# Third layer of a graph network with an expert stage: matrix splits, one norm and two statistics at other places in the queues

## The chip, the cores and the metric

One Trainium2 chip, eight cores. Each core runs the same program on one of eight graphs; the cores exchange nothing. The time is the device time of the slowest core in microseconds (us), and less is better. The engines of a core are TensorE (PE in the profile; its weight loads are PEld), VectorE (DVE), ScalarE (ACT), GpSimd (POOL) and SyncE (SP, which here only starts DMAs).

## What is computed

For each of eight graphs, `x` has 1024 rows of 256 and `adj` is a 0/1 matrix of 1024 x 1024. Layer norm of `x`, then three layers of graph attention, added to `x`; then again a layer norm, the expert stage, and a second addition:

```python
for l in range(3):                       # the graph network
    scores = leaky_relu(si + sj + b, 0.2), masked by adj or the diagonal
    agg = softmax(scores) @ x
    h = layernorm(x + agg) * g1 + beta1
    x = layernorm(h + gelu(h @ W1 + b1) @ W2 + b2) * g2 + beta2
# the last stage
normed = layernorm(xf) * ln_g + ln_b
x_attn = normed @ attn_w.T + attn_b + xf
y = gelu(x_attn @ fc1.T + fc1_b) @ fc2.T + fc2_b      # one expert for each half of the rows
out = gelu(y @ next_w.T + next_b)
```

W1 is 256 x 1024, W2 is 1024 x 256, `attn_w` and `next_w` are 256 x 256.

## The kernel before, in words

**Halves, units and tiles.** The 1024 rows are two halves (A and B) of 512 rows, and a half is four row tiles of 128 (`r` 0 to 3). A unit is one half in one layer; the third layer has units 4 (A) and 5 (B). After the layers come the two halves of the last stage, units 6 and 7. The inner width of 1024 is worked through as eight inner tiles of 128 (`k` 0 to 7).

**Split precision.** The big products run in 16 bits with both factors split into a high part (rounded, made by ACT) and a low part (what is left, made by DVE), and three products are summed: high by high, low by high, high by low. The weights of the layers and of the experts come in chunks, and each is split by `split_high` (ACT, line 1126) and `split_low` (DVE, line 677). The two square matrices of the last stage, `attn_w` (m = 0) and `next_w` (m = 1), are split by `square_high_part(m)` (ACT, line 1129) and `square_low(m)` (DVE, line 757). PE waits for the first in `attention` (line 1467) and for the second in `last_product` (line 1504).

**Queues.** Nothing is scheduled at run time: each engine has one list, in the order in which its function in the kernel writes it, and semaphores join the lists. An engine whose next instruction waits does nothing else meanwhile.

**Inner tiles of a half.** For each `k` PE makes six products (`hidden`, line 1420) into one of four banks; ACT applies gelu in place (line 1103) and writes the high part (line 1109), one tile behind; DVE writes the low part (`hidden_low`, line 668), which frees the bank. So PE's tile k waits for DVE's low part of tile k - 4 (line 1413). Behind the eight tiles PE makes the sums of row tiles 0 and 1 (`sums`, line 1444, 48 products in the order below), and then those of row tiles 2 and 3, 24 products each:

```python
FIRST_TWO = ((0, 0, KH - 2), (1, 0, KH - 4), (0, KH - 2, KH), (1, KH - 4, KH))    # row tile, from k, to k
```

For each row tile DVE adds the sum to `h` (`second_sum`, line 700) and takes its statistics (`second_stats`, lines 717 and 721); POOL makes 1/sqrt(variance + eps) by a power (`second_power`, lines 345, 346, 363); ACT normalises (`second_norm`, line 1012); and POOL applies scale and offset (`affine`, lines 404 and 409, in the third layer with the sum with `x`).

**Third layer, where the last stage begins early.** While PE works on B's inner tiles, the rows of half A go through the front of the last stage. Per row tile: `front_stats` (DVE, lines 534 and 535) on the affine's result, a power (POOL), `front_first` (DVE, line 744: the layer norm between the network and the last stage, and its statistics in 534 and 535), a power and a shift (POOL, 346 and 371), and `front_second` (the last stage's own norm: ACT for half 0, DVE for half 1). When all four are there PE turns them (`front_turn`, line 1460), between the sums of row tiles 1 and 2 of half B; ACT moves the results (`front_moves`, lines 1140, 1143, 1148), DVE makes low parts (`turned_norm_low`, line 763), and PE multiplies by `attn_w` (line 1475).

POOL's list in this stretch, which the diff does not touch, is, for the row tiles r of half A: `second_power` 0 and 1, `affine` 0, `second_power` 2, `affine` 1, `second_power` 3, `affine` 2, front power of `front_stats` 0, `affine` 3, and then

```python
for kind, r in ((2, 1), (3, 0), (3, 1), (2, 2), (2, 3), (3, 2), (3, 3)):    # 2: for front_first, 3: for front_second
```

DVE in `last_b2` (lines 685 and 688) prepares `h` of half B, between the second sums of half A.

Of the kernel before, what the change touches and what calls it, by code (L numbers as in the profile page):

```python
# [35 lines left out]
def adj_ffn_kernel(nc, x, adj, attn_rows, attn_b, w1, w2, bias1, b2_rows, rows, norm_cols, ffn_cols, out_cols,  # L36
# [3 lines left out]
    L = attn_rows.shape[0]  # L40
# [4 lines left out]
    UR = 4  # L45
# [10 lines left out]
    with ExitStack() as ctx:  # L56
# [452 lines left out]
        def _(dve):  # L509
# [245 lines left out]
            def square_low(m):  # L755
                dve.wait_ge(square_high, m + 1)
                dve.scalar_tensor_tensor(square16[:, m, 1], SQUARES[m][:], W_SCALE, square16[:, m, 0], ALU.mult, ALU.subtract)\
                    .then_inc(square_split, 1)

            def turned_norm_low(f):  # L760
                for d in range(KD):
                    dve.wait_ge(front_moved, f * 3 * KD + KD + d + 1)
                    dve.scalar_tensor_tensor(n16[:, 1, d], agg[2 + d][:, 0:U], IN_SCALE, n16[:, 0, d], ALU.mult, ALU.subtract)\
                        .then_inc(nT_low, 1)

            def expert_low(f, d):
                a, b = OUT_COLS[f][0]
                dve.wait_ge(yT_ready, f * KD + d + 1)
                dve.scalar_tensor_tensor(y16[:, 1, d, a:b], y_bank[0][d][:, 0:b - a], IN_SCALE, y16[:, 0, d, a:b],
                                         ALU.mult, ALU.subtract).then_inc(y_low, 1)  # L770
# [85 lines left out]
            for l in range(L):  # L856
                A, B = HALVES * l, HALVES * l + 1
                chunks = iter(range(*splits(l)))
                if l == 0:
                    for it in range(0, UR, 2):  # L860
                        for half in range(HALVES):
                            row_max(l, half, it)
                            row_max(l, half, it + 1)
                    guard(A)
                    start_dots(0, UR, NT)
                    need(step(start_scores(0, UR, NT)))
                    columns(0, 1)
                    scores(A, 0)
                    scores(A, 1)
                    for t in range(2, NT):  # L870
                        scores(A, t)
                        if t < UR + 2:
                            for it in (UR + (t - 2) // 2 * 2, UR + (t - 2) // 2 * 2 + 1):
                                row_max(l, t % 2, it)
                        if t == UR + 1:
                            guard(B)
                    score_rows(0)
                else:
                    late = LATE_ROWS[l]
                    for it in range(UR):  # L880
                        row_max(l, 1, it)
                    guard(A)
                    row_max(l, 1, UR)
                    scores(A, UR)
                    row_max(l, 1, UR + 1)
                    scores(A, UR + 1)
                    for it in late:
                        row_max(l, 0, it)
                        if it == late[0]:
                            scores(A, UR + 2)  # L890
                        row_max(l, 1, it)
                    guard(B)
                    scores(A, UR + 3)
                for t in range(NT):
                    scores(B, t)
                if l == 0:

                    dve.wait_ge(consts_in, 6 * 16)
                    dve.tensor_scalar(norm_col[:], norm_col[:], IN_SCALE, None, ALU.mult).then_inc(cols_scaled, 1)
                first_sums(A, (0, 1))  # L900
                first_sums(A, (2, 3))
                for r in range(UR):
                    first_shift(A, r)
                first_sums(B, (0, 1))
                if l == 0:
                    split_low(next(chunks))
                    split_low(next(chunks))
                if 0 < l < L - 1:
                    split_low(next(chunks))
                first_shift(B, 0)  # L910
                first_shift(B, 1)
                for d in range(KD):
                    turned_low(A, d)
                first_sums(B, (2, 3))
                if l == 0:
                    split_low(next(chunks))
                for k in range(KH):
                    hidden_low(A, k)
                    if k < 2:
                        first_shift(B, 2 + k)  # L920
                    if l and 2 <= k < (5, 6)[l - 1]:
                        split_low(next(chunks))
                    elif l == 0 and k == 2:
                        split_low(next(chunks))
                    elif l == 0 and k in (4, 6):
                        score_rows(k // 2)
                if l + 1 == L:
                    square_low(0)
                turned_low(B, 0)
                for r in range(UR):  # L930
                    second_sum(A, r)
                    second_stats(A, r)
                    if r == 1:
                        turned_low(B, 1)
                    if l < 2 and r == 1:
                        split_low(next(chunks))
                    if l + 1 == L and r == 2:
                        square_low(1)
                    if l + 1 == L and r:
                        last_b2(((), (0,), (1,), (2, 3))[r])  # L940
                if l + 1 == L:
                    front_stats(0, 0)
                for k in range(KH):
                    hidden_low(B, k)
                    if l + 1 < L and k == 0:
                        near_scores(l)
                        columns(l + 1, 0)
                    if l + 1 == L:
                        for do, r in (((front_stats, 1),), ((front_first, 0),), ((front_first, 1), (front_stats, 2)), ((front_stats, 3),),
                                      ((front_first, 2),), ((front_first, 3),), (), ())[k]:  # L950
                            do(0, r)
                        continue
                    if k == 1:
                        split_low(next(chunks))
                    for it in ((), (), (), (0,), (1, 2), (3,), (UR,), (UR + 1,))[k]:
                        row_max(l + 1, 0, it)
                        if it == UR - 1:
                            guard_near(l + 1)
                if l + 1 < L:
                    scores(HALVES * (l + 1), 0)  # L960
                for r in range(UR):
                    second_sum(B, r)
                    second_stats(B, r)
                    if l + 1 < L and r in (0, UR - 1):
                        for t in ((1,), (), (), (2, 3))[r]:
                            scores(HALVES * (l + 1), t)
                    elif l + 1 == L and r == 3:
                        front_stats(1, 0)
                    if l + 1 == L and r == 1:
                        turned_norm_low(0)  # L970
                    if l + 1 == L and r == 2:
                        attention_out(0)
# [8 lines left out]
            chunks = iter(range(*splits(L)))  # L981
            for c in range(W1_CHUNKS):
                split_low(next(chunks))
            expert_low(0, 0)
            turned_norm_low(1)
            expert_low(0, 1)
# [12 lines left out]
        def _(act):  # L999
# [189 lines left out]
            for l in range(L):  # L1189
# [39 lines left out]
                for k in range(KH):  # L1229
                    hidden(A, k)  # L1230
                    if k in (2, 4):
                        first_norm(B, 1 + k // 2)
                if l + 1 == L:
                    square_high_part(0)
                turned(B)
                for r in range(UR):
                    if r < (2, 2, 0)[l]:
                        split_high(next(chunks))
                    if l + 1 == L and r == 0:
                        square_high_part(1)  # L1240
                    if r >= 2:
                        second_norm(A, r - 2)
                for k in range(KH):
                    hidden(B, k)
                    if l + 1 == L and k in (0, 1):
                        second_norm(A, 2 + k)
                if l + 1 < L:
                    second_norm(A, 2)
                    second_norm(A, 3)
# [18 lines left out]
                    exps(HALVES * (l + 1), UR - 1)  # L1268
                else:
                    for r in range(UR):  # L1270
                        front_second(0, r)
                    front_moves(0, 0, KD)
                    second_norm(B, 0)
# [8 lines left out]
            chunks = iter(range(*splits(L)))  # L1282
            for c in range(W1_CHUNKS):
                split_high(next(chunks))
            expert_out(0, 0)
            front_moves(1, 0, 2 * KD)
            expert_out(0, 1)
# [373 lines left out]
```

## Time and profile before

| | |
|---|---|
| median of 3 runs | 337.0 us (336.98 to 337.03) |
| the profiled execution | 337.25 us |
| its span (first to last instruction, slowest core, core 1) | 335.5 us |
| spans of the eight cores | 332.0 to 335.5 us |
| PE busy | 304.8 us, 91% |
| DVE busy | 268.5 us, 80% |
| ACT busy | 232.9 us, 69% |
| POOL busy | 205.7 us, 61% |

The span is that of the slowest core; the time of the execution is 1.75 us longer than it. "Busy" is the time in which an instruction ran on the engine, over the whole span; it says nothing of which engine sets the pace in a certain stretch. All times below are microseconds from the start of the span of core 1. A row of a timeline gives the start of a group of like instructions, how long it lasted, the engine, the line and the shapes; in brackets the idle time before it and what ended it.

### The profile page before, as it was taken

Reading aid. Unit: us, or ns where it says so; the run is one execution under the profiler, and the core shown is the slowest. Engines: PE = TensorE matmul, PEld = TensorE weight load, DVE = VectorE, ACT = ScalarE, POOL = GpSimd, SP = SyncE. Lnnn points to the kernel's source line nnn. Section 1 sums busy time; section 2 is a strip of 40 time slices with the busy share of each in tenths; the row PEclk is TensorE's granted clock in tenths of the full one; section 3 lists DMA queues with packets and bytes.
Section 4 is the critical chain, followed back from the end, with each engine's and each line's share of the span. In section 5 each row is a group of like instructions: output and inputs, shape, how many; then the busy total and the mean of one; then the engine's idle time right before and its main releaser. Section 6 shows DMA issues by size and latency. Waiting matters only on the chain.

```text
span 335.5 us, 5488 instructions; the slowest of 8 cores (332.0 to 335.5 us)
## 1 busy us (share of the span) xinstructions
PE 304.8 (91%) x1828; PEld 213.2 (64%) x1828; DVE 268.5 (80%) x713; ACT 232.9 (69%) x407; POOL 205.7 (61%) x321
## 2 busy tenths in 40 slices
PE   2367999999999889999999988999999899999996
PEld 0346888568478577846847857784683675454484
DVE  3999698898998779869899877976999867948531
ACT  2797777893688586779468858678928565857842
POOL 0517496797957569757695756979989666600000
PEclk9997999999999999999999999999999999999999
DMA  6899610420110000013111002000530000000101
GB/s 178 250 321 255 195 54 10 169 75 2 60 65 0 2 1 0 1 64 134 57 63 64 1 0 93 35 1 2 148 104 0 3 0 1 2 0 0 64 0 63
DMA packets 11437, 21.28 MB, mean 63 GB/s; under 512 B 1425, under 2 KB 8081, under 8 KB 11282
## 3 DMA queue, kind: packets, MB, share of 16 engines
q1 hardware_dynamic: 11120, 20.88, 19.7%
q8 instruction: 14, 0.23, 0.3%
q14 instruction: 13, 0.11, 0.1%
q10 hardware_dynamic: 290, 0.07, 0.1%
HBM read 19.89 MB, written 1.05 MB: 62 GB/s over the span
## 4 chain that ended last, share of the span: by engine, by line
PE 43%; DVE 23%; POOL 16%; ACT 8%; issue 8%; DMA 2%; DVEq 0%; ACTq 0%
PE agg L1380 10%; PE agg L1420 6%; PE ff L1444 5%; PE work L1420 5%; PE ff L1496 5%; POOL rstd L346 4%; DVE prob L613 3%; DVE junk L529 3%; DVE prob L668 3%; PE ff L1380 2%; DVE w2s L677 2%; POOL var_e L345 2%; PE work L1475 2%; POOL X L404 2%; PE work L1496 2%
## 5 line engine op out<-in xcount | busy, mean ns | idle before, releaser
L1380 PE MATMUL agg<-X,prob 128*128 128x257 f32 x288 | 68.8, 390 | 5.9 <-ACT prob L1059 5.9
L1444 PE MATMUL ff<-w2s,prob 128*128 128x256 f16 x576 | 64.6, 273 | 0.0
L1380 PEld LDWEIGHTS agg<-X,prob 128*128 128x128 f32 x288 | 54.2, 194 | 15.4 <-ACT prob L1059 8.4
L387 POOL TENSOR_TENSOR prob<-prob,nbr_t 128x512 f32<-128x512 f32 x43 | 51.5, 1220 | 19.8 <-DVE prob L613 19.8
L1444 PEld LDWEIGHTS ff<-w2s,prob 128*128 128x128 f16 x576 | 56.1, 98 | 7.4
L1420 PE MATMUL work<-inT,w1s 128*128 128x512 f16 x192 | 45.5, 380 | 1.5 <-DVE prob L668 0.8
L1420 PE MATMUL agg<-inT,w1s 128*128 128x512 f16 x192 | 45.3, 380 | 1.7 <-DVE prob L668 1.5
L1059 ACT ACTIVATE prob<-prob,s 128x512 f32<-128x512 f32 x48 | 33.4, 714 | 12.1 <-POOL prob L387 11.5
L1012 ACT ACTIVATE h<-h,shift,rstd 128x256 f32<-128x256 f32 x48 | 27.5, 595 | 18.9 <-POOL shift L363 14.1
L346 POOL TENSOR_TENSOR rstd<-var_e,neg_half 128x1 f32<-128x1 f32 (+1 forms) x58 | 35.2, 607 | 4.5
L345 POOL TENSOR_TENSOR var_e<-mv,eps_row 128x1 f32<-128x1 f32 (+1 forms) x58 | 15.3, 263 | 35.9 <-DVE mv L653 11.1
L1420 PEld LDWEIGHTS agg<-inT,w1s 128*128 128x128 f16 x192 | 18.0, 98 | 26.9 <-DVE prob L668 6.9
L1420 PEld LDWEIGHTS work<-inT,w1s 128*128 128x128 f16 x192 | 18.3, 98 | 24.0 <-DVE inT L664 2.1
L1103 ACT ACTIVATE work<-work,bias1s 128x512 f32<-128x512 f32 x32 | 21.3, 665 | 16.8 <-PE work L1420 16.1
L668 DVE TENSOR_TENSOR prob<-work,prob 128x512 f16<-128x512 f32 x32 | 21.8, 683 | 8.6 <-ACT prob L1109 8.6
L613 DVE SCALAR_TENSOR_TENSOR prob<-work,s,hT_rest 128x512 f32<-128x512 f32 x32 | 22.2, 742 | 3.7 <-PE work L1348 3.1
L1103 ACT ACTIVATE agg<-agg,bias1s 128x512 f32<-128x512 f32 x32 | 21.3, 664 | 5.0 <-PE agg L1420 3.7
L529 DVE CUSTOM_DVE_ANT_0 junk<-h,attn_row 128x256 bf16<-128x256 f32 x48 | 23.9, 527 | 0.3
L1380 PE MATMUL ff<-X,prob 128*128 128x257 f32 x96 | 22.7, 387 | 1.0 <-ACT prob L1059 0.9
L668 DVE TENSOR_TENSOR prob<-agg,prob 128x512 f16<-128x512 f32 x32 | 21.6, 680 | 2.3 <-ACT prob L1109 2.2
L404 POOL TENSOR_TENSOR X<-h,row_s 128x256 f32<-128x256 f32 x24 | 19.5, 813 | 5.4 <-ACT h L1012 5.4
L1380 PEld LDWEIGHTS ff<-X,prob 128*128 128x128 f32 x96 | 17.7, 190 | 5.5 <-ACT prob L1059 3.3
(171 smaller groups left out, 573.2 us busy)
## 6 DMA issues: line engine op xcount, KB each, us to landing
chunk<-in_w SPq DMA_DIRECT2D x20, 512.0 KB, 4.2
prob<-in_adj SPq DMA_DIRECT2D x8, 512.0 KB, 15.3
row_s<-in_rows SPq DMA_DIRECT2D x1, 1536.0 KB, 26.3
h<-in_x SPq DMA_DIRECT2D x2, 512.0 KB, 5.9
nbr<-in_x SPq DMA_DIRECT2D x2, 512.0 KB, 4.1
attn_row<-in_attn_rows SPq DMA_DIRECT2D x1, 512.0 KB, 27.7
out<-nbr_t SPq DMA_DIRECT2D x2, 256.0 KB, 2.1
out<-nbr_t SPq DMA_DIRECT2D x4, 128.0 KB, 1.9
```

The source lines that it names most:

```text
L346: pool.tensor_tensor(rstd[:, which, a:b], var_e[:, which, a:b], neg_half[:, a:b], ALU.pow)\
L387: pool.tensor_tensor(prob[:, 1 - half, t], prob[:, 1 - half, t], nbr_t[:, t, half * U:(half + 1) * U], ALU.subtract)\
L404: ins = pool.tensor_tensor(X[:, t, 0:D], h[:, t], row_s[:, l, 2], ALU.mult)
L529: junk_steps[slot] = step(dve.tensor_tensor_reduce(junk[:, slot, 0:n], in0, in1, 1.0, start, op0, op1, accum))
L613: dve.scalar_tensor_tensor(prob[:, 1 - half, t], bank[:, 0:U], s8[:, t:t + 1], H_row[:, half], ALU.add, ALU.max)\
L668: dve.tensor_tensor(hid[:, k, 1], hid_bank(u, k)[:, 0:U], hid[:, k, 0], ALU.subtract).then_inc(hid_low, 1)
L1012: act.activation(dst, src, ACT.Identity, scale=rstd[:, which, t:t + 1], bias=shift[:, which, t:t + 1])\
L1059: act.activation(prob[:, 1 - u % HALVES, t], prob[:, 1 - u % HALVES, t], ACT.Exp, bias=s2[:, t:t + 1])\
L1103: act.activation(bank, bank, ACT.Gelu, bias=bias1s[:, stage, k:k + 1], scale=1.0 / (W_SCALE * IN_SCALE)).then_inc(gelu_done, 1)
L1380: ins = pe.matmul(sum_bank[half][r][:, 0:D + 1], prob[:, 1 - half, t, r * P:(r + 1) * P], X[:, t, :], start=(t == 0 or bool(near) and t == ...
L1420: ins = pe.matmul(hid_bank(u, k)[:, 0:U], w1s[:, slot, i, d, k * P:(k + 1) * P], inT[:, half, j, d], start=(d == 0 and i + j == 0), stop=( ...
L1444: ins = pe.matmul(ff[r % 2][:, 0:D], hid[:, k, i, r * P:(r + 1) * P], w2s[:, slot, j, k], start=(k == 0 and i + j == 0), stop=(k == KH - 1 ...
```

## The change

On DVE, in the third layer, `square_low(0)` and `square_low(1)` leave the place between half A's and half B's inner tiles. The first now stands in front of `turned_norm_low(0)`, behind the second sums of row tiles 0 and 1 of half B; the second behind the two `split_low` in front of `expert_low(0, 0)`. On ACT the two `square_high_part` leave the same stretch; the first now stands in front of `front_second(0, 3)`, the second behind the two `split_high` in front of `expert_out(0, 0)`. The second norm of row tile 3 of half A moves on ACT from behind inner tile 1 of half B to behind inner tile 3. On DVE `front_stats` 2 moves from behind inner tile 2 to behind 3, `front_stats` 3 from 3 to 4, `front_first` 2 from 4 to 5, and `front_first` 3 from 5 to 6. No instruction is added or taken away.

```diff
@@ vector @@
-                if l + 1 == L:
-                    square_low(0)
                 turned_low(B, 0)
                 for r in range(UR):
                     second_sum(A, r)
...
-                    if l + 1 == L and r == 2:
-                        square_low(1)
                     if l + 1 == L and r:
                         last_b2(((), (0,), (1,), (2, 3))[r])
...
                     if l + 1 == L:
-                        for do, r in (((front_stats, 1),), ((front_first, 0),), ((front_first, 1), (front_stats, 2)), ((front_stats, 3),),
-                                      ((front_first, 2),), ((front_first, 3),), (), ())[k]:
+                        for do, r in (((front_stats, 1),), ((front_first, 0),), ((front_first, 1),), ((front_stats, 2),),
+                                      ((front_stats, 3),), ((front_first, 2),), ((front_first, 3),), ())[k]:
                             do(0, r)
...
                     if l + 1 == L and r == 1:
+                        square_low(0)
                         turned_norm_low(0)
...
             for c in range(W1_CHUNKS):
                 split_low(next(chunks))
+            square_low(1)
             expert_low(0, 0)
@@ scalar @@
-                if l + 1 == L:
-                    square_high_part(0)
                 turned(B)
                 for r in range(UR):
...
-                    if l + 1 == L and r == 0:
-                        square_high_part(1)
                     if r >= 2:
                         second_norm(A, r - 2)
                 for k in range(KH):
                     hidden(B, k)
-                    if l + 1 == L and k in (0, 1):
-                        second_norm(A, 2 + k)
+                    if l + 1 == L and k in (0, 3):
+                        second_norm(A, 3 if k else 2)
...
                     for r in range(UR):
+                        if r == UR - 1:
+                            square_high_part(0)
                         front_second(0, r)
...
             for c in range(W1_CHUNKS):
                 split_high(next(chunks))
+            square_high_part(1)
             expert_out(0, 0)
```

## Rows read from the trace of the kernel before

**Rows 1.** Busy time by window: window, length, then each engine's, clock, DMA.

```profile
262.70:335.50 72.80, 69.27 (x441) 43.50 (x439) 44.25 (x91) 44.71 (x78) 18.75 (x43) 0.99 0.04 15
```

**Rows 2.** The chain that ended last, 256 to 272: start, length, what.

```profile
257.73 0.64 POOL X L409
...
258.59 0.56 POOL rstd L346
...
259.17 0.42 DVE h L744
...
261.43 1.47 PE work L1420 x6
262.89 5.24 PE ff L1444 x48
```

**Rows 3.** PE's timeline: sums of A, inner tiles of B, sums of B.

```profile
239.89 10.70 PE L1444 MATMUL ff<-w2s,prob 128*128 128x256 f16 x96
250.43 1.46 PE L1420 MATMUL work<-inT,w1s 128*128 128x512 f16 x6
...
254.31 2.75 PE L1420 MATMUL work<-inT,w1s 128*128 128x512 f16 x12
257.26 1.47 PE L1420 MATMUL agg<-inT,w1s 128*128 128x512 f16 x6 [0.19 <-DVE prob L668]
259.11 1.47 PE L1420 MATMUL agg<-inT,w1s 128*128 128x512 f16 x6 [0.39 <-DVE prob L668]
...
262.73 5.40 PE L1444 MATMUL ff<-w2s,prob 128*128 128x256 f16 x48
267.97 1.04 PE L1460 MATMUL agg<-ident,h 128*128 128x128 f32 x8
```

**Rows 4.** DVE's timeline in the same stretch and at the new places.

```profile
243.37 0.82 DVE L757 SCALAR_TENSOR_TENSOR attn_row<-attn_ws,attn_row 128x512 f16<-128x512 f32 x1
...
249.10 0.66 DVE L757 SCALAR_TENSOR_TENSOR attn_row<-next_ws,attn_row 128x512 f16<-128x512 f32 x1
249.67 0.95 DVE L685 TENSOR_TENSOR h<-h,row_s 128x256 f32<-128x256 f32 x1
...
251.00 0.42 DVE L700 SCALAR_TENSOR_TENSOR h<-ff,h 128x256 f32<-128x256 f32 x1
...
256.51 0.69 DVE L668 TENSOR_TENSOR prob<-agg,prob 128x512 f16<-128x512 f32 x1 [0.48 <-ACT prob L1109]
...
260.18 0.39 DVE L534 BATCH_NORM_STATS2 stats<-X 128x6 f32<-128x256 f32 x1
...
265.56 0.68 DVE L668 TENSOR_TENSOR prob<-work,prob 128x512 f16<-128x512 f32 x1
...
272.22 1.29 DVE L763 SCALAR_TENSOR_TENSOR prob<-agg,prob 128x512 f16<-128x512 f32 x2 [2.94 <-ACT prob L1148]
...
298.65 0.69 DVE L769 SCALAR_TENSOR_TENSOR nbr_t<-ff,nbr_t 128x512 f16<-128x512 f32 x1 [2.36 <-ACT nbr_t L1159]
```

**Rows 5.** ACT's timeline: the moved norm, a gelu, high parts, the new places.

```profile
254.81 0.60 ACT L1012 ACTIVATE h<-h,shift,rstd 128x256 f32<-128x256 f32 x1 [0.42 <-POOL shift L363]
255.32 0.64 ACT L1103 ACTIVATE agg<-agg,bias1s 128x512 f32<-128x512 f32 x1
255.89 0.59 ACT L1109 ACTIVATE prob<-agg 128x512 f16<-128x512 f32 x1
256.37 0.66 ACT L1103 ACTIVATE work<-work,bias1s 128x512 f32<-128x512 f32 x1
...
266.37 0.60 ACT L1012 ACTIVATE nbr<-h,shift,rstd 128x256 f32<-128x256 f32 x1 [0.67 <-POOL shift L371]
...
297.33 0.66 ACT L1157 ACTIVATE ff<-ff,out_col 128x512 f32<-128x512 f32 x1 [4.49 <-PE ff L1496]
```

**Rows 6.** POOL's timeline: the affine beside DVE work and alone.

```profile
249.25 1.09 POOL L409 TENSOR_TENSOR X<-X,nbr 128x256 f32<-128x256 f32 x1
...
256.92 0.73 POOL L404 TENSOR_TENSOR X<-h,row_s 128x256 f32<-128x256 f32 x1
```

## The prediction, made before the changed kernel had run

> **What bounds the kernel now.** I read the windows first, then the chain of waits, then each engine's timeline over the edited stretch. Engines are written PE, DVE, ACT and POOL, times are microseconds from the start of the span, and "tile k" is one of the eight inner (hidden) tiles of the second half, B, of the third layer.
>
> The window from 262.7 to the end shows PE busy for 69.27 of 72.80 [rows 1]. From the end of B's tiles on, PE sets the pace, so what moves that moment moves the end of the span. The chain of waits says what sets that moment [rows 2]: before 262.7 it runs through POOL (the layer's affine on the fourth row tile of half A, which ends with line 409, then a power on line 346), from there into DVE (first norm of front tile 1, line 744), and by way of DVE's remainder of tile 3 (line 668) into PE's tile 7 (261.43) and the 48 products of the sums (5.24).
>
> PE's timeline shows what can be won [rows 3]. Tiles follow each other every 1.29 (three of them from 250.43 to 254.31), each ending 1.47 after its start. Tiles 5, 6 and 7 could start at 256.90, one and two tiles later. They start at 257.26, 259.11 and 261.43. The lost time is 0.36, 0.56 and 1.03, together 1.95. Each waits for a bank that DVE's line 668 frees, four tiles back. After them the sums run without a gap from 262.73 to 267.97, but only just. Their 34th product needs the remainder of tile 7. It comes up at 262.73 + 33 x 0.109 = 266.33, and DVE ends that remainder at 265.56 + 0.68 = 266.24 [rows 4]. With the hand-off of 0.06 from DVE to PE (256.51 + 0.69 = 257.20, PE starts at 257.26 [rows 3, 4]) that is 266.30. So tile 7's remainder on DVE ties with PE: a DVE that is later there stalls PE one for one, and an earlier DVE pays only together with earlier tiles.
>
> **The change, part by part.**
>
> 1. The two low splits leave the stretch before B's tiles. They took at most 0.82 (at 243.37) and 0.57 (249.10 to 249.67) of DVE [rows 4]. Little of that 1.4 reaches the tiles. The fourth second sum of half A must wait for PE's 96 products, which end at 239.89 + 10.70 = 250.59 [rows 3]; DVE now takes it at 251.00 [rows 4] and can take it at 250.62. DVE keeps 0.38.
>
> 2. The two high splits leave ACT there, a half microsecond each. ACT then stands idle for PE and POOL anyway, so this gives nothing, except that it lets item 1 happen: the turned halves come earlier too.
>
> 3. The near second norm (fourth tile of A) moves from behind tile 1 to behind tile 3 on ACT. Before, it starts at 254.81, ahead of tile 2's gelu [rows 5]. Without it, tile 2's gelu starts at PE's end of tile 2, 254.49, plus 0.03 (the hand-off from ACT to DVE, 256.48 to 256.51 [rows 4, 5]; I take it for PE to ACT too), so tile 1's high half, 0.57 behind [rows 5], starts at 255.10 and not 255.89, and ends at 255.69. DVE gets tile 1's remainder done at 255.72 + 0.69 = 256.41, and tile 5's wait on PE is gone: it starts at 256.90, 0.36 earlier.
>
> Now what is late. In the new order the norm waits for tile 3's gelu and tile 2's high half. PE ends tile 3 at 254.31 + 1.47 = 255.78 [rows 3]. Gelu 255.81, high half 0.57 later, norm 0.48 later (255.89 to 256.37 [rows 5]), end 0.60 later: 257.47. POOL's affine of this tile stands in order ahead of every power that the front needs from tile 1 on, and POOL is untouched by the diff. It started at 256.92 without a wait [rows 6]; now it starts at 257.53 (hand-off taken as 0.06), 0.61 later, though POOL itself is free from about 256.6, its own chain being 0.3 earlier. Behind it: 0.81 to line 409, 0.86 from there to the power, 0.56 for the power itself (256.92, 257.73, 258.59 [rows 2, 6]). That ended at 259.15 and ends now at 259.76. DVE's first norm of front tile 1, at 259.17 before [rows 2], cannot start before 259.78.
>
> 4. In front of that, DVE is early. The power for front tile 0 ends at about 256.6 (256.92 less the 0.3 of POOL's chain), its norm takes 1.01 (259.17 to 260.18 [rows 2, 4]), and tile 2's remainder runs from 257.64 to 258.30. PE's tile 6 starts at 258.36, 0.75 earlier. If POOL's chain gained nothing, these would be 0.3 later, and nothing behind them would change. Then DVE stands still for some 1.5 (258.2 to 259.78), and tile 3's remainder is queued behind the norm.
>
> 5. The two front statistics move one tile each. Their cost, about 0.55 each, is the same; only the order changes. Tile 3's remainder now stands directly behind the 1.01 of the norm, and takes 0.66 as the one of tile 7 does 0.68: from 260.79 to 261.45. PE's tile 7 starts at 261.51, where it was 261.43 [rows 2]. All three gains in PE are gone again at tile 7.
>
> 6. From that norm to tile 7's remainder DVE holds the same nine pieces in either order (three first norms, two statistics, four remainders). Before they took 265.56 - 259.17 = 6.39 [rows 2, 4] with no idle time. So the remainder starts at 266.17, ends at 266.85, and PE can go on at 266.91 where the tied point was 266.33. Fifteen products are left, 15 x 0.109 = 1.64: PE ends the two sums at 268.55, and it was 267.97 [rows 3]. **The sum is +0.58.**
>
> 7. The front's transposes also wait for ACT's fourth front normalisation, at 266.37 before [rows 5]. Its input comes 1.19 later, because the last first norm now stands behind tile 6: about 267.56, done at 268.16. The sums end at 268.55, so a slack of 0.4 is left (0.94 before).
>
> 8. The splits in their new places cost nothing. The first high split fills ACT's wait in front of that fourth normalisation (0.67 before [rows 5], about 1 now). The first low split, at most 0.82 long, falls into the 2.94 in which DVE waits for ACT [rows 4]. The second high split falls into ACT's 4.49 in front of 297.33 [rows 5], the second low one into DVE's 2.36 in front of 298.65 [rows 4]. If one of these covers were gone, the price would be one split, 0.5 to 0.8.
>
> No DMA, queue of SP or POOL instruction is moved. Everything behind 268 follows PE, so the 0.58 travels to the end.
>
> **The unknown.** The affine's line 409 took 0.64 in the chain [rows 2], but it took 1.09 once, at 249.25, beside DVE work on two SBUF tensors (249.10 and 249.67) [rows 4, 6]. In its new place (258.3 to 258.9) it could cost 0 to 0.45 more: an end at +0.58 or +1.03. Below, the hand-offs could be 0.03 each, an end at +0.5. I take no stretch, since DVE holds no work with two SBUF sources there: a statistics, an aggregate, a remainder that reads PSUM, then a wait.
> The Trainium skill (SBUF — State Buffer, section Who interferes with whom) says that a VectorE instruction blocks a GpSimd one that reads SBUF when both of its inputs are in SBUF, and not with one input there. By that rule there is no stretch and the sum is +0.58; by the stretched row it would be +1.03. The trace agrees at 249.25.
>
> **Against the measurements.** The profiled execution took 337.25 with a span of 335.5; the median of the three runs is 337.0, 0.25 less. I add 0.58 to the median: **337.6**. About 0.2% (0.67 us) is what a measurement of this kernel can tell from no change, so this is 0.17%, just inside.
>
> **Rivals.**
> - *The relief reaches PE (faster).* If POOL's power came before DVE asks for it (258.2), the norm would start 0.95 earlier than before, tile 7 at 259.95, its remainder would end at 265.3, and the sums at 265.36 + 1.64 = 267.0: -0.97, 336.0. For it: DVE is ahead there, and the 1.95 of stalls is real. Against it: the queue on POOL and PE's end of tile 3, which no edit moves. 12%.
> - *A tie (no change).* The affine begins earlier than I think, or the norm overtakes nothing that counts, and tile 7's remainder is 0 to 0.3 later: 337.0 to 337.3. 12%.
> - *The affine is stretched (slower).* Place: POOL at 257.5 to 259. Price: 0.45 more, +1.03, 338.0. It decides once DVE work with two SBUF inputs falls beside it, or once POOL gives up another 0.4, for then the fourth normalisation binds as well. 12%.
> - *The change does not do what it says:* excluded by the order of the queues, since every engine runs its own list in order.
>
> **How the numbers follow.** My case has 64%. It lies between +0.4 and +0.8, around +0.58, and its upper part passes 0.67: about 40 of the 64 are within 0.2%, 24 slower. With the rivals: faster 0.12, same 0.52, slower 0.36. The range 336.9 to 338.2 holds my case, the tie and most of the stretched one, and leaves out the fast rival.
>
> **What the changed profile would show.** Right: PE's tile 5 without a wait, tile 6 some 0.16 late, tile 7 a wait of nearly two, from its possible start at 259.66 to 261.5; DVE idle 1.5 in front of line 744 with POOL line 346 named; POOL line 404 waiting for ACT line 1012 for 0.9; a new wait of about 0.5 inside the 48 products for line 668; the two new places of the splits inside old idle time. Wrong: line 404 not waiting, or starting before 257.2; tile 7 starting below 261; front transposes that start later than the sums end; DVE or ACT late at 272 or 298.

## The result, and the profile after

The changed kernel takes 337.84 us (median of 18 runs), the kernel before, run beside it, 337.16 us. The ratio is 1.0018 with a 95% interval of 1.001 to 1.0026: slower by 0.18%, about 0.6 us. In a few executions, of the kernel before too (one of its 18 here, 378.80, and three of 26, 357.24 to 378.47, beside the run with the norm behind tile 4 below), some cores show a lower granted clock and take longer; the ratios leave these out.

The time was lost in one place, and the same on every core. The measure for this and for all experiments is the **stretch** from PE's first product of inner tile 0 of half B (third layer) to the first front transpose. It was 17.54 to 17.57 us on the eight cores before (250.43 to 267.97 on core 1 [rows 3]) and is 18.14 to 18.15 us now: +0.60. What lies behind the stretch is the same to a tenth: 67.4 to 67.5 us on all cores of both kernels. All rows of after are from its slowest core, core 0, whose tile 0 starts at 250.14. PE's lines have numbers lower by 3 and ACT's lower by 2 than before (1417 for 1420, 1441 for 1444, 1010 for 1012).

PE's timeline, with the wait before a group in brackets:

```profile
250.14 1.46 PE L1417 MATMUL work<-inT,w1s 128*128 128x512 f16 x6
251.43 2.75 PE L1417 MATMUL agg<-inT,w1s 128*128 128x512 f16 x12
254.02 2.75 PE L1417 MATMUL work<-inT,w1s 128*128 128x512 f16 x12
256.61 2.75 PE L1417 MATMUL agg<-inT,w1s 128*128 128x512 f16 x12
261.24 1.47 PE L1417 MATMUL work<-inT,w1s 128*128 128x512 f16 x6 [1.87 <-DVE prob L668]
262.55 3.77 PE L1441 MATMUL ff<-w2s,prob 128*128 128x256 f16 x33
266.65 1.81 PE L1441 MATMUL ff<-w2s,prob 128*128 128x256 f16 x15 [0.33 <-DVE prob L668]
268.29 1.04 PE L1457 MATMUL agg<-ident,h 128*128 128x128 f32 x8
```

The reader is to see three things beside [rows 3]. Tiles 5 and 6 are now one group without a wait: those two stalls are gone. Tile 7 waits for all of it, 1.87 by the profile. And the 48 products of the sums, one group before, are broken behind the 33rd: a new wait at the point that tied before.

The chain that ended last says who is behind tile 7:

```profile
255.52 0.66 ACT work L1101
256.18 0.52 ACT prob L1107
256.70 0.49 ACT h L1010
257.19 0.07 issue
257.26 0.74 POOL X L404
258.00 0.07 issue
258.06 0.64 POOL X L409
...
258.93 0.56 POOL rstd L346
259.49 0.03 issue
259.51 0.42 DVE h L744
...
265.93 0.67 DVE prob L668
266.60 0.05 issue
266.65 1.81 PE ff L1441 x15
```

It goes from ACT's gelu of tile 3 through a high part, the moved norm (1010), POOL's affine (404, 409) and power to DVE's first norm of front tile 1, and along DVE to the remainder of tile 7. Before, ACT was not in this part of the chain [rows 2].

ACT, POOL and DVE at the joint (a timeline row can start a little before its step in the chain, as the chain counts from the end of the piece before it):

```profile
256.58 0.60 ACT L1010 ACTIVATE h<-h,shift,rstd 128x256 f32<-128x256 f32 x1
```

```profile
257.26 0.73 POOL L404 TENSOR_TENSOR X<-h,row_s 128x256 f32<-128x256 f32 x1 [1.36 <-ACT h L1010]
258.06 0.64 POOL L409 TENSOR_TENSOR X<-X,nbr 128x256 f32<-128x256 f32 x1
```

```profile
257.04 0.66 DVE L668 TENSOR_TENSOR prob<-agg,prob 128x512 f16<-128x512 f32 x1
259.51 0.41 DVE L744 TENSOR_SCALAR h<-X,mv,rstd 128x256 f32<-128x256 f32 x1 [1.82 <-POOL rstd L346]
```

And the fourth front normalisation and the splits at their new places, first ACT, then DVE:

```profile
265.77 0.60 ACT L1010 ACTIVATE nbr<-h,shift,rstd 128x256 f32<-128x256 f32 x1 [0.76 <-POOL shift L371]
266.28 0.61 ACT L1127 ACTIVATE attn_row<-attn_ws 128x512 f16<-128x512 f32 x1
267.32 0.60 ACT L1010 ACTIVATE nbr<-h,shift,rstd 128x256 f32<-128x256 f32 x1 [0.43 <-POOL shift L371]
...
293.08 0.62 ACT L1127 ACTIVATE attn_row<-next_ws 128x512 f16<-128x512 f32 x1
297.67 0.66 ACT L1155 ACTIVATE ff<-ff,out_col 128x512 f32<-128x512 f32 x1 [3.96 <-PE ff L1493]
```

```profile
269.51 0.66 DVE L757 SCALAR_TENSOR_TENSOR attn_row<-attn_ws,attn_row 128x512 f16<-128x512 f32 x1
272.54 1.29 DVE L763 SCALAR_TENSOR_TENSOR prob<-agg,prob 128x512 f16<-128x512 f32 x2 [2.37 <-ACT prob L1146]
...
296.55 0.68 DVE L757 SCALAR_TENSOR_TENSOR attn_row<-next_ws,attn_row 128x512 f16<-128x512 f32 x1
298.99 0.69 DVE L769 SCALAR_TENSOR_TENSOR nbr_t<-ff,nbr_t 128x512 f16<-128x512 f32 x1 [1.75 <-ACT nbr_t L1157]
```

Every cover held: waits of 4.49, 2.94 and 2.36 [rows 4, 5] shrank by the split that was put into them to 3.96, 2.37 and 1.75, and none vanished. The fourth normalisation ends at 267.32 + 0.60 = 267.92, 0.37 before PE asks for it at 268.29.

### The profile page after: what moved, and what is told of

Its sections match the earlier page's. It is cut to its first block, busy times and chain, and to the rows that moved or that the text cites. A ratio compares the mean times of both kernels' runs of the same rounds, so it can differ in the third digit from the quotient of the medians.

```text
span 335.8 us, 5485 instructions; the slowest of 8 cores (332.3 to 335.8 us)
## 1 busy us (share of the span) xinstructions
PE 305.6 (91%) x1825; PEld 214.1 (64%) x1828; DVE 268.0 (80%) x713; ACT 233.0 (69%) x407; POOL 205.2 (61%) x321
## 4 chain that ended last, share of the span: by engine, by line
PE 46%; DVE 22%; POOL 13%; ACT 8%; issue 7%; DMA 2%; DVEq 0%; ACTq 0%
PE agg L1377 10%; PE ff L1441 8%; PE agg L1417 7%; PE work L1417 6%; PE ff L1493 5%; DVE prob L613 3%; DVE junk L529 3%; DVE prob L668 3%; POOL rstd L346 3%; PE ff L1377 2%; PE work L1472 2%; ACT prob L1107 2%; PE work L1493 2%; PE agg L1457 2%; POOL h L396 2%
```

## The experiments

All stretches are read from the traces, one profiled execution of each kernel, as above, and agree within 0.04 us over the eight cores unless said. Ratios are to the kernel before, run on the same chip.

**One part of the change undone: the norm put back.**

```diff
-                    if l + 1 == L and k in (0, 3):
-                        second_norm(A, 3 if k else 2)
+                    if l + 1 == L and k in (0, 1):
+                        second_norm(A, 2 + k)
```

> The measure is the stretch from PE's first product of inner tile 0 of half B (third layer) to PE's first front transpose: 17.55 us before, 18.15 us with the change, the same on all eight cores. Here the change is kept, but the near second norm goes back to its place behind inner tile 1. My theory (the norm makes POOL's affine late, everything else of the change is free or a small gain): the affine no longer waits, POOL's power for front tile 1 ends 0.35 us earlier than before the change, and the stretch is 17.15 us (17.1 to 17.3), the time about 0.4 us under the kernel before. Rival (the loss comes from the splits at their new places or from the order of the statistics): the stretch stays at 18.1 us or above, the time 0.6 us over.

Measured: stretch 16.75 us, ratio 0.9976 (0.9966 to 0.9986). The affine follows the power in front of it without a wait, and the power for front tile 1 ends at 258.14 (core 1, tile 0 at 250.20), so 7.94 behind tile 0; the affine is the first two rows:

```profile
255.92 0.72 POOL L404 TENSOR_TENSOR X<-h,row_s 128x256 f32<-128x256 f32 x1
256.73 0.64 POOL L409 TENSOR_TENSOR X<-X,nbr 128x256 f32<-128x256 f32 x1
257.32 0.19 POOL L345 TENSOR_TENSOR var_e<-mv,eps_row 128x1 f32<-128x1 f32 x1
257.59 0.55 POOL L346 TENSOR_TENSOR rstd<-var_e,neg_half 128x1 f32<-128x1 f32 x1
```

Before the change it was 259.15 - 250.43 = 8.72 [rows 2, 3]. The rival fails: the norm alone turns a gain into a loss. But the gain is 0.80, twice what was expected, since POOL's chain came forward by 0.78 and not by 0.35. In the changed kernel the norm's new place therefore costs 18.15 - 16.75 = 1.40.

**The norm alone, in the kernel before.** The same lines as above, exchanged the other way.

> The kernel before with the norm alone moved behind inner tile 3; splits and statistics stay where they were. My theory: POOL's affine waits for ACT as it does with the change, and the stretch from tile 0 to the first front transpose is 18.15 to 18.2 us against 17.55, the whole loss of the change with a third of its edits. Rival (splits or statistics): 17.55 us, no change.

Measured: 18.17 us, ratio 1.0015 (1.0004 to 1.0026). As expected: +0.62. On POOL the affine waits 0.59 for ACT, and PE's tile 7 for DVE:

```profile
256.96 0.73 POOL L404 TENSOR_TENSOR X<-h,row_s 128x256 f32<-128x256 f32 x1 [0.59 <-ACT h L1012]
```

The same end as with the whole change. What the splits give POOL is of no use once POOL waits for ACT.

**The splits alone, in the kernel before.** The four moves of the diff that stands ahead, norm and statistics as before.

> The kernel before with the four splits alone at their new places; norm and statistics stay where they were. My theory: the 1.4 us taken off VectorE shrink to about 0.35, what is left once VectorE waits for TensorE's sums and POOL's chain starts 0.34 earlier: stretch 17.2 us (17.1 to 17.3), time 0.35 us under the kernel before. Rival (a split lands on the critical path, in front of the front normalisation or of the last stage): 17.6 us or more, or the part behind the stretch grows above 67.5 us. Rival (full relief): 16.2 us.

Measured: 16.77 us, behind it 67.4 to 67.5, ratio 0.998 (0.997 to 0.999). The direction was right, the size (0.35) was under half of 0.78, and the full relief of 1.35 did not come. So the loss does not come from the new places either.

**The order of the statistics alone, in the kernel before.** The list in the diff with its eight places, nothing else.

> The kernel before with the new order of statistics and first norms alone. My theory: tile 3's remainder comes 0.5 us earlier, so TensorE's tile 7 starts 0.5 us earlier (10.5 instead of 11.0 us behind tile 0), but the remainder of tile 7 is where it was, and the sums wait for it instead: stretch 17.5 to 17.55 us, time unchanged. Rival (the new order saves what tile 7 gains): 17.05 us. Rival (the new order costs): 17.8 us or more.

Measured: tile 7 starts 10.47 to 10.50 behind tile 0 (11.00 before), stretch 17.51 to 17.55, ratio 1.0001 (0.9991 to 1.001). Half a microsecond gained at tile 7 is given back, all but 0.03, at the 34th product of the sums, where PE now waits for DVE. This is the clearest sign that DVE's remainder of tile 7, not PE's tiles, sets the end of the stretch.

**POOL's power in front of the waiting affine.**

```diff
                     front_power(2, 0)
+                    front_power(2, 1)
                     affine(A, UR - 1)
-                    for kind, r in ((2, 1), (3, 0), (3, 1), (2, 2), (2, 3), (3, 2), (3, 3)):
+                    for kind, r in ((3, 0), (3, 1), (2, 2), (2, 3), (3, 2), (3, 3)):
```

> The changed kernel, with one exchange on POOL: the power for front tile 1 stands in front of the affine of row tile 3 and not behind it. The norm stays behind inner tile 3. My theory (the norm costs only because POOL's powers queue behind the affine that waits for it): the affine still waits, but VectorE's first norm of front tile 1 starts 7.5 us behind tile 0 (8.97 before the exchange in the changed kernel's order, 8.74 in the kernel before), tile 7 starts 9.2 to 9.3 us behind tile 0, and the stretch is 16.25 us (16.2 to 16.5) against 18.15; time about 1.3 us under the kernel before, ratio 0.996. Rival (a late affine binds elsewhere, through the statistics or the shifts behind it): 17 us or more.

Measured: 16.60 us, ratio 0.9972 (0.9959 to 0.9986); tile 7 starts 9.30 behind tile 0. The affine still waits, 0.58 for ACT, with the norm where the change put it, and yet 1.55 of the stretch is gone against the changed kernel. So the loss is not the late norm as such: it is what queued behind it on POOL. The stretch missed the expected range by 0.1. DVE's first norm of front tile 1 starts 7.50 behind tile 0, as expected; in the changed kernel it started 9.37 behind (259.51 - 250.14), not the 8.97 that the expectation names. DVE's rows on core 1 (tile 0 at 250.00; DVE's lines are one higher here, 669 for 668 and 745 for 744) show where the rest went:

```profile
257.50 0.50 DVE L745 TENSOR_SCALAR h<-X,mv,rstd 128x256 f32<-128x256 f32 x1
258.03 0.43 DVE L535 BATCH_NORM_STATS2 stats<-h 128x6 f32<-128x256 f32 x1
...
260.84 0.66 DVE L669 TENSOR_TENSOR prob<-agg,prob 128x512 f16<-128x512 f32 x1
261.65 0.41 DVE L745 TENSOR_SCALAR h<-X,mv,rstd 128x256 f32<-128x256 f32 x1 [0.15 <-POOL rstd L346]
```

The first norm at 257.50 takes 0.50, beside the affine, where it takes 0.41 alone; and the third one starts 0.81 behind a remainder where 0.57 is usual, as its power is late: 0.09 + 0.24, the missing third of a microsecond.

**The norm one place earlier, behind tile 2** (`k in (0, 2)` in the changed kernel).

> The changed kernel with the norm behind inner tile 2, between its places before (1) and after (3). My theory: ScalarE ends it 5.75 us behind tile 0, when POOL's chain has just come free (5.75), so nothing waits and the stretch is that of the norm put back, 16.75 us (16.7 to 16.85); the loss begins only with the next place. Rival (each place behind costs its share): 17.4 us, halfway.

Measured: 16.85 us, ratio 0.9984 (0.9973 to 0.9996). Within 0.1 of the norm put back. Places 1 and 2 differ by 0.1, place 3 costs 1.3 more: no share for each place, but a point from which POOL waits.

**The norm one place later, behind tile 4** (`k in (0, 4)` in the changed kernel).

> The changed kernel with the norm one inner tile later still, behind 4. My theory: one tile of TensorE is 1.30 us, ScalarE, POOL and VectorE pass it on one for one: stretch 18.15 + 1.30 = 19.45 us (19.35 to 19.6), tile 7 starts 12.4 us behind tile 0, time 1.3 us over the changed kernel. Rival (slack behind the affine takes part of it): under 19.0 us.

Measured: in the profiled execution (350.59 us) the stretch on cores 2 and 7 is 19.44 us and tile 7 starts 12.39 behind tile 0, both as expected: one tile later is one tile lost. On the other six it is 20.4 to 20.6, and on four of those the part behind it took 79.3 to 79.6 us, not 67.5. All four runs lay far above the kernel before (median 337.19 us on that chip): 350.56, 350.59, 362.62 and 370.88. That is four of four, against three of 26 for the kernel before. The expected time (1.3 over the changed kernel) was missed by 11 us and more, and what the trace shows was in no theory: PE's granted clock. The window rows of core 2 and then of core 0 (busy times as in [rows 1]; the granted clock is the third number from the end):

```profile
260.00:262.00 2.00, 0.23 (x2) 0.11 (x2) 1.88 (x5) 0.34 (x1) 1.74 (x6) 1.00 0.00 0
262.00:264.00 2.00, 2.00 (x15) 1.31 (x14) 1.93 (x7) 0.69 (x2) 1.46 (x6) 1.00 0.00 0
...
270.00:280.00 10.00, 9.99 (x78) 7.38 (x77) 7.14 (x14) 5.58 (x11) 5.97 (x11) 1.00 0.00 1
```

```profile
260.00:262.00 2.00, 0.87 (x3) 0.33 (x4) 1.93 (x6) 0.00 (x0) 1.65 (x7) 0.68 0.00 0
262.00:264.00 2.00, 2.00 (x7) 0.83 (x6) 1.93 (x6) 0.10 (x1) 1.31 (x3) 0.50 0.02 4
264.00:266.00 2.00, 2.00 (x20) 1.75 (x19) 1.90 (x7) 1.97 (x4) 1.06 (x4) 0.97 0.00 0
266.00:268.00 2.00, 2.00 (x21) 1.79 (x19) 0.47 (x1) 1.78 (x4) 0.98 (x3) 1.00 0.00 0
268.00:270.00 2.00, 2.00 (x19) 1.88 (x18) 1.62 (x5) 0.10 (x1) 0.70 (x2) 0.90 0.04 8
270.00:280.00 10.00, 10.00 (x66) 7.39 (x65) 6.91 (x14) 6.07 (x11) 6.00 (x12) 0.81 0.00 0
```

Both cores had the same wait of 3.15 in front of tile 7 (3.16 on core 2). Core 2 kept the higher level. Core 0 fell to half, 1.2 GHz, about where the wait ended, stayed there for about three microseconds, came back to 1.00, and from about 269 on ran at 0.81 to the end. That the wait brings the fall is the likely reading; no run here separates it from other causes.

**One split alone, the second.** In the kernel before, only `square_high_part(1)` and `square_low(1)` at their new places.

> The kernel before with the split of the second matrix alone at its new places; the first split, the norm and the statistics stay. The two splits together gave 0.78 us (17.55 to 16.77), where 0.35 was expected. My new theory: POOL's chain sets the pace there, and each split gives it a part: this one line 409 at its 0.64 to 0.73 us instead of 1.09, about 0.4 us, stretch 17.15 us (17.05 to 17.3). Rival (all of it comes from the first split, by the earlier start of the chain): 17.5 us or more. Rival (all from this one): 16.8 us.

Measured: 17.08 us, ratio 0.9987 (0.9977 to 0.9997): 0.47 of the 0.78. POOL's chain starts where it did before (line 404 of the first affine 1.99 ahead of tile 0). What is gained is in two of its rows: line 409 takes 0.83 and not 1.09, and the power behind it, line 346, 0.55 and not 0.74, together 0.45. The expectation had the size and one of the two rows.

**The earlier norm with the power in front.** `front_power(2, 1)` first, as above, and the norm behind tile 2.

> The changed kernel with the power for front tile 1 in front of the affine (as in the run before) and the norm behind inner tile 2 instead of 3. With the power in front alone, the stretch was 16.60 us, 0.35 over what I expected: POOL's chain behind the affine still came late for the third first norm (0.24 us between VectorE's pieces there), and a first norm ran beside the affine (0.09). My theory: the earlier norm takes the wait for ScalarE off the affine (0.58 us in that run), so the third first norm is in time again: stretch 16.35 us (16.25 to 16.5), ratio to the kernel before 0.9965. Rival (the order of POOL's later powers holds it back, not the affine): 16.6 us again.

Measured: 16.45 us on six cores and 16.63 on two, ratio 0.9976 (0.9966 to 0.9985). The third first norm is in time again (it starts 0.58 behind the remainder). What keeps the stretch above 16.35 is the first norm of front tile 1: beside the affine it takes 0.60 instead of 0.41, and 0.80 on the two cores with 16.63. By the stretch this is the shortest of all kernels here, 1.10 under the kernel before and 1.70 under the changed one; by the times it can't be told from the norm put back or from the power in front alone.

**One split alone, the first.**

```diff
             def square_low(m):
-                dve.wait_ge(square_high, m + 1)
+                dve.wait_ge(square_high, 2 - m)
...
-                pe.wait_ge(square_split, 1)
+                pe.wait_ge(square_split, 2)
```

and `square_high_part(0)` and `square_low(0)` at their new places in the kernel before.

> The kernel before with the split of the first matrix alone at its new places (the counts of the two splits' semaphores exchanged, since the second is now made first). Both splits gave 0.78 us, the second alone 0.47. My theory: they add up, and this one gives the other 0.31 us: stretch 17.25 us (17.15 to 17.35). Rival (the two overlap, because the second lies where the first makes room): 17.1 us or under. Rival (the first alone gives nothing, as the chain waits for TensorE's sums): 17.5 us or more.

Measured: 16.87 to 16.91 us, ratio 0.9973 (0.9957 to 0.9988): 0.67 of the 0.78. The expected sum is wrong; the two overlap by 0.47 + 0.67 - 0.78 = 0.36, as its first rival had it. Here POOL's chain starts 0.48 earlier (line 404 of the first affine 2.47 ahead of tile 0), since DVE reaches half A's second sums earlier.

## Why the prediction was right, and where it was not

Forecast were +0.58 on 337.0, so 337.6 us, and a range of 336.9 to 338.2. Measured were 337.84, and +0.60 in the stretch. The forecast took 0.2% as what can be told from no change; with 18 runs of each kernel the interval (0.10% to 0.26%) excludes no change, so the loss is real, though below 0.2%.

*What bounds, and the tie.* The stretch ends when DVE ends tile 7's remainder. The statistics alone showed it: 0.5 earlier at tile 7, nothing at the end.

*Items 1, 2 and POOL's chain (too small).* DVE took the fourth second sum at 250.34 with PE's products started at 239.63, a gain of 0.40 (0.38 forecast). But POOL's chain was put at 0.3 earlier, for which the prediction gives no row, and it was 0.78 (norm put back). The fourth second sum is not what moved it: from the first affine to the front power POOL has no wait in either kernel. First the kernel before, then the changed one:

```profile
248.44 0.73 POOL L404 TENSOR_TENSOR X<-h,row_s 128x256 f32<-128x256 f32 x1
249.25 1.09 POOL L409 TENSOR_TENSOR X<-X,nbr 128x256 f32<-128x256 f32 x1
...
252.61 0.78 POOL L409 TENSOR_TENSOR X<-X,nbr 128x256 f32<-128x256 f32 x1
```

```profile
247.66 0.73 POOL L404 TENSOR_TENSOR X<-h,row_s 128x256 f32<-128x256 f32 x1
248.47 0.72 POOL L409 TENSOR_TENSOR X<-X,nbr 128x256 f32<-128x256 f32 x1
...
251.47 0.86 POOL L409 TENSOR_TENSOR X<-X,nbr 128x256 f32<-128x256 f32 x1
```

Against tile 0 (250.43 and 250.14) the first affine starts 0.49 earlier, its line 409 is 0.37 shorter, and that of the second affine 0.08 longer: 0.49 + 0.37 - 0.08 = 0.78. So the start was taken too small, and the shorter row was left out, though the prediction had it and used it to bound the moved affine. The term did not touch the sum, as POOL then waited for ACT, but it set too low what the change could give without its norm, and it explains the wait at line 404: 1.36 and not 0.9.

*Item 3, the moved norm.* Behind tile 0, ACT's norm started at 256.58 - 250.14 = 6.44 (forecast, from its end at 257.47: 257.47 - 0.60 - 250.43 = 6.44), POOL's affine at 7.12 (7.10), DVE's first norm at 9.37 (9.35).

*Items 4 and 5.* Tile 6 started without a wait, where 0.16 was forecast, since POOL's chain was earlier still, and tile 7 at 11.10 behind tile 0 (11.08). DVE stood for 1.82, where 1.5 was forecast, for the same reason.

*Item 6, the sum.* From the first norm to the remainder DVE took 265.93 - 259.51 = 6.42 (6.39 forecast), and the stretch grew by 0.60 (0.58).

*Items 7 and 8.* A slack of 0.37 in front of the transposes (0.4 forecast), and covers that held, see above. The prediction's 0.94 for the slack before has a hand-off of 0.06 taken off that its 0.4 has not: 267.97 - 266.37 - 0.60 = 1.00.

*The unknown.* The moved affine took its unstretched time, 0.64 in line 409. DVE stood idle beside it (257.70 to 259.51), so this row alone can't tell whether work with one SBUF input would have stretched it. The row in front of it can: line 404 (257.26 to 257.99) ran beside a remainder on DVE that reads PSUM and one SBUF tensor (257.04 to 257.70) and took its usual 0.73. The Trainium skill (SBUF — State Buffer, Who interferes with whom) told this apart beforehand, and the trace agrees. Where a split on DVE, with two SBUF inputs, now runs beside POOL (269.51 to 270.17), POOL's line 345 at 269.68 takes 0.54 and not 0.19, as the same rule has it, and nothing on the way to the end waits for that.

*The rivals.* The fast one, -0.97, did not happen, and its condition was named: POOL's power in time. With the condition met by exchanging two entries of POOL's list, the stretch was 0.95 under the kernel before. The changed kernel itself could not meet it: the power stood behind the affine, and the affine behind ACT's norm, which follows PE's tile 3.

**In short:** the change holds a gain of 0.78 (splits), one of nothing (statistics) and a loss of 1.40 (norm), where the same sum, with the 0.35 first expected of the splits, would put the norm at 0.93. The sum came out right all the same, and not by luck, because the wait on ACT hides whatever POOL gained before it; for the same reason it was no test of that gain.

## What to carry to other kernels

An instruction that its own readers don't need yet may still stand in front of others in a third engine's queue. Before a step is put off, look for the first instruction that waits for it and read on in that engine's list: here one entry of POOL's list, moved by one place, was worth 1.55 us, more than the whole change. When work is taken off one engine, look also at the rows of the others beside it: the second split, moved alone, gave 0.47, and 0.45 of that were shorter rows on POOL. And a relief of a tile loop is worth only what reaches the last tile; a time of its own for a stretch, read on eight cores, tells 0.05 us, where the total tells 0.3.

## What was not expected of the hardware

In one profiled execution a wait of 3.15 us on PE, otherwise fully busy, was accompanied on six of eight cores by a fall of the granted clock to half, between 0.5 before the end of the wait and 0.8 behind it, and on four of them (0, 1, 4 and 5) by 0.81 to the end, 12 us for those cores; two cores with the same wait kept the full clock. In the profiled executions of the eleven other kernels, with waits up to 1.87 us in the same place, the granted clock stayed at 1.00 on all cores from 100 to 325 us. So one more inner tile of delay went with 13 us in the two shorter of the four executions, and not with 1.3. The records of the matmuls show it too: the six products of tile 7 took 2.74 on core 0 and 1.47 on core 2. Why some cores fell and others didn't is open; it wasn't tried, and neither was the same kernel profiled a second time.

Two splits on DVE, moved away one at a time, gave 0.67 and 0.47 us, and together 0.78. POOL's rows account for the overlap. Where the second split stays, it hits other rows once the first is gone: not line 409 of the first affine (0.73, and 0.72 with both moved), but line 345 behind it (0.64, and 0.37 with both moved), while the power behind that takes 0.61 and not 0.74, and the next line 409 takes 0.83 and not 0.86. So it still costs 0.27 - 0.13 - 0.03 = 0.11, which is 0.78 - 0.67, where it cost 0.45 in POOL's rows with the first in place.
